# Row maxima of an attention kernel: one transfer between two SBUF tiles becomes a write to HBM and a read back

## The chip, the cores and the metric

The kernel runs on one core of one Trainium2 chip. The metric is device time of one execution in microseconds (us), lower is better. A core has TensorE (PE, with its weight loads PEld), VectorE (DVE), ScalarE (ACT), GpSimd (POOL) and SyncE (SP). Each engine runs its own instruction stream in order and waits on semaphores for the others. SP computes nothing here: it issues nearly all DMAs, one after the other.

## The reference, cut to what matters

16 batches of 256 tokens of width 128 go through a windowed cross-attention with 16 heads of width 8, and then through a top-2 mixture of 8 experts.

```python
x = x + _L0_xattn_ref(_layernorm(x), ctx_1024, ctx_1024, ...)   # q, k, v, o weights and biases
x = x + _L0_ffn_ref(_layernorm(x), router_w, w1, w2)
# attention, of each batch and head:
q = apply_rope(q) * d ** (-0.5)
k = apply_rope(k)
scores = jnp.einsum('bhqd,bhqwd->bhqw', q, k_win)      # each query sees 65 keys: itself and 64 before
m = jnp.max(scores, axis=-1, keepdims=True)
e = jnp.exp(scores - m)
denom = jnp.sum(e, axis=-1, keepdims=True)
ctx = jnp.einsum('bhqw,bhqwd->bhqd', e / denom, v_win)
# experts: softmax over 8, top 2, at most 1281 tokens an expert
h = jax.nn.silu(jnp.einsum('ech,ehf->ecf', buf, w1))
out_buf = jnp.einsum('ecf,efh->ech', h, w2)
```

## The kernel before, in words

The program has two parts. The first, up to about 335 us of the span, does attention and routing for the 16 batches, and ends with the scatter of each token's row into per-expert queues in HBM. The second runs the 8 experts over those queues.

The first part is a software pipeline written out by hand. `steps` calls, on every engine, `body(k, par, pair)` for k = -4 to 17 (k = 2 to 9 as a hardware loop). In one step the engines work on several batches: normalisation of batch k+4 and projection of k+3, scores by query of batch k+1 and the first unit of k+2, scores by key, exponentials and weighted values of batch k, output projection of k-1, routing of k-2.

Each batch's scores are computed twice. **Scores by query** (`scores_by_query`, 8 units a batch) put queries on partitions, so that DVE can take row maxima over keys (line 874, tile `maxima`). **Scores by key** (`scores_by_key`, also 8 units) put keys on partitions, which is what the product with the values wants, and they must come out with the maximum already subtracted. For that, minus the maximum of every query is an extra pair of rows (high and low bf16 part) in the packed query operand `q_pack`, against rows of ones in `k_pack`. The way of the maxima is:

- DVE splits them into two bf16 parts (`max_parts`, lines 885 and 888), for heads 0 to 7 (half 0) and heads 8 to 15 (half 1);
- PE transposes them (line 553), ACT copies the result to `maxT[half]`, 32 partitions x 128 values of bf16, 8 KB (line 756, semaphore `mt_s`);
- SP moves `maxT[half]` to partitions 49 and 50 of `q_pack` (function `maxima`, line 369, semaphore `m_packed0` or `m_packed1`);
- PE's `scores_by_key` waits for `m_packed0` ahead of unit 0 of batch k, and for `m_packed1` ahead of unit 4.

The rest of `q_pack` and `k_pack` comes through HBM: POOL makes the third bf16 part of rotated q and k (line 1301, semaphore `part3`), SP writes all parts to `q_scratch` and `k_scratch` (`parts_out`, lines 339 and 344, six DMAs, 768 KB), and reads them back in four quarters (`pack`, lines 357 and 359, the first of them after `scr_w`, the landing of all six).

On SP a step k stands in this order: `pack(k+1, 3)`, `parts_out(k+2)`, `maxima(k, half 1)`, `pack(k+2, 0)`, loads of context and x, `maxima(k+1, half 0)`, `pack(k+2, 1)`, the store of `base` (line 389), the load of `xres`, `pack(k+2, 2)`.

On POOL a step is one series: base and tags (lines 1281, 1282), a power for the first norm (1287), the sum of q and k after rotation (1295, waits for DVE's line 978), two subtractions (1298, 1301), a power for the second norm (1305, waits for DVE's line 939), and from k = 2 four indirect DMAs (1249) that scatter the rows of batch k-2.

Matmuls in helpers are recorded under line 451, so PE's rows go by tiles: `bank<-q_pack,k_pack` with 8 in a row is one unit of scores by key, `bank<-k_pack,q_pack` one of scores by query, `bank<-xcT,wts` a projection. In a steady step, the four groups of scores by key after the row `bank<-xcT,wts 128x256 x4` of q begin with unit 4.

Of the kernel before, what the change touches and what calls it, by code (L numbers as in the profile page):

```python
# [35 lines left out]
P = 128  # L36
# [47 lines left out]
def build(nc, x, ctx_in, weights, col_bias, row_bias, consts, consts16, q_rows, k_rows, w1, w2, out):  # L84

    scr_q = nc.dram_tensor("q_scratch", [2, MASK_ROW, HEADS * TOKENS], BF16).ap()
    scr_k = nc.dram_tensor("k_scratch", [2, FLAG_ROW, HEADS * TOKENS], BF16).ap()
    queues = nc.dram_tensor("queues", [EXPERTS * QUEUE + 4 * TOKENS, ROW], F32).ap()

    es = ExitStack()  # L90
    with es:
# [99 lines left out]
        S = {}  # L191
        for name in """consts_in masks_in pack_rows_in masks_made vbias_mm obias_s x_in c_in bias_s bias_made init_made spare_made init_out dump_out v_ones counted half_set
            stats1_s mv1_s var1_s rstd1_s xn1_s xt_mm xct_s q_mm k_mm roped_q roped_k qk_s part1 rest_s part2 part3
            scr_w packed0 packed1 packed2 packed3 a_mm max_s mparts mt_mm mt_s m_packed0 m_packed1 v_mm v_s b_mm prob_s pv_mm csb_s
            ct_mm rec_s norm_s ctxt_mm ctxt_s y_mm xr_in x1_s stats2_s mv2_s var2_s rstd2_s xn2_s
            tags_set rowcopy_s base_s tok_s base_out0 base_out1 xn2t_mm xn2t_s logit_mm top_s exp_gate gate_s both_s prefix_mm ranked
            router indexed xs_cleared past_dve past_pool past_sp scattered0 scattered1
            xs_in vacant_s tags_s w_in w_hi w_lo xt2_mm xt_hi xt_lo up_mm silu_s h_hi h_lo down_mm yt_s yt_mm ys_s added0 added1 added2""".split():
            S[name] = sem(name)
# [25 lines left out]
        def apart(eng, name):  # L225


            eng.sem_inc(S[name], 1)
# [47 lines left out]
        def _(sp):  # L276
# [86 lines left out]
            def maxima(j, par, half):  # L363

                if not on(j):
                    return
                after(sp, "mt_s", 2, j, half + 1)
                apart(sp, "past_sp")
                sp.dma_start(q_pack[par][MAX_ROWS:MAX_ROWS + 2, 8 * half:8 * half + 8, :].rearrange("p h t -> p (h t)"),
                             maxT[half][:]).then_inc(S[f"m_packed{half}"], 16)  # L370

            def body(k, par, pair):
# [6 lines left out]
                maxima(k, par, 1)  # L379
# [5 lines left out]
                maxima(k + 1, other, 0)  # L385
                pack(k + 2, par, 1)
                if on(k - 2):
                    after(sp, "base_s", 1, k - 2)
                    sp.dma_start(out[bass.ds((k - 2) * TOKENS, TOKENS), :].rearrange("(t p) c -> p t c", p=P),
                                 base[par][:]).then_inc(S[f"base_out{par}"], 16)  # L390
                if on(k):
# [341 lines left out]
        def _(act):  # L733
# [17 lines left out]
            def copy_maxima(j, half):  # L751
# [3 lines left out]
                after(act, f"m_packed{half}", 16, j - 1)  # L755
# [645 lines left out]
```

## Time and profile before

| | |
|---|---|
| median of 3 runs | 548.71 us (547.39 to 551.64) |
| the profiled execution, its own time | 548.71 us |
| its span, first to last instruction | 546.7 us (2.0 us lie around it) |
| busy PE, DVE, ACT, POOL | 75%, 62%, 48%, 63% of the span |
| mean granted TensorE clock | 0.89 of full speed |
| DMA `q_pack<-maxT` | 32 issues of 8.0 KB |

The profile is one execution. Its page sums up the whole span; the trace behind it can be asked for stretches. Busy shares are means over two parts with different limits, so that a change in the first part has to be read from the timelines of that part.

### The profile page before, as it was taken

Reading aid. Unit: us, or ns where it says so; the run is one execution under the profiler, and the core shown is the slowest. Engines: PE = TensorE matmul, PEld = TensorE weight load, DVE = VectorE, ACT = ScalarE, POOL = GpSimd, SP = SyncE. Lnnn points to the kernel's source line nnn. Section 1 sums busy time; section 2 is a strip of 40 time slices with the busy share of each in tenths; the row PEclk is TensorE's granted clock in tenths of the full one; section 3 lists DMA queues with packets and bytes.
Section 4 is the critical chain, followed back from the end, with each engine's and each line's share of the span. In section 5 each row is a group of like instructions: output and inputs, shape, how many; then the busy total and the mean of one; then the engine's idle time right before and its main releaser. Section 6 shows DMA issues by size and latency. Waiting matters only on the chain.

```text
span 546.7 us, 16515 instructions
## 1 busy us (share of the span) xinstructions
PE 408.4 (75%) x5570; PEld 321.4 (59%) x5570; DVE 340.3 (62%) x1055; ACT 262.4 (48%) x578; POOL 344.4 (63%) x289
## 2 busy tenths in 40 slices
PE   3463589889999898899998610899887977989300
PEld 2243367667777677677677510688676866867200
DVE  4784377878898787897877521577563655635200
ACT  1111256545555545555555301788765856657000
POOL 7442033477767777767765873048778787787784
PEclk9996789999999999999999755799988989789755
DMA  9996777588888778798883445236455454432332
GB/s 184 224 232 169 187 204 195 160 180 178 189 184 197 162 181 174 153 200 187 183 167 43 55 81 114 78 66 119 66 108 89 65 82 64 76 34 27 32 29 19
DMA packets 89039, 70.24 MB, mean 128 GB/s; under 512 B 9120, under 2 KB 75936, under 8 KB 88480
## 3 DMA queue, kind: packets, MB, share of 16 engines
q1 hardware_dynamic: 68000, 60.09, 41.7%
q0 software_dynamic: 20992, 9.53, 19.4%
q8 instruction: 28, 0.46, 0.4%
q14 instruction: 19, 0.16, 0.1%
HBM read 38.85 MB, written 30.74 MB: 127 GB/s over the span
## 4 chain that ended last, share of the span: by engine, by line
POOL 26%; issue 16%; DMA 5%; PE 5%; SPq 1%; ACT 1%; DVE 1%; POOLq 0%; ACTq 0%; DVEq 0%
POOL out L1325 17%; POOL queues L1249 6%; PE bank L451 4%; DMA out<-ys,row_token 3%; POOL base L1281 1%; DMA xs<-queues 1%; DMA queues<-rows,index 1%; PE bank L670 1%; DMA q_pack<-maxT 0%; POOL parts L1301 0%; POOL rest L1298 0%; SPq L344 0%; DVE xTp L1135 0%; DVE ys L1184 0%; SPq L339 0%
## 5 line engine op out<-in xcount | busy, mean ns | idle before, releaser
L1325 POOL DMA_INDIRECT out<-ys,row_token x88 | 139.1, 1580 | 67.8 <-DVE ys L1184 31.7
L1249 POOL DMA_INDIRECT queues<-rows,index x64 | 100.6, 1572 | 19.7 <-issue 19.4
L874 DVE TENSOR_REDUCE maxima<-bank 128x4 f32<-128x512 f32 x128 | 87.0, 683 | 33.2 <-PE bank L451 31.7
L742 ACT ACTIVATE probs<-bank 128x512 f32<-128x512 f32 x128 | 76.4, 597 | 52.4 <-PE bank L451 51.6
L451 PE MATMUL bank<-xTp,w1p 128*128 128x512 f32 (+1 forms) x288 | 73.7, 413 | 12.3 <-DVE xTp L1135 12.1
L451 PEld LDWEIGHTS bank<-xTp,w1p 128*128 128x128 f32 x288 | 55.1, 217 | 25.0 <-issue 8.3
L451 PE MATMUL bank<-k_pack,q_pack 128*64 128x128 bf16 x1024 | 54.8, 232 | 16.6 <-DMA k_pack<-k_scratch 15.1
L845 ACT ACTIVATE hid<-bank 128x512 f32<-128x512 f32 (+1 forms) x96 | 53.8, 561 | 27.0 <-PE bank L451 26.5
L451 PE MATMUL bank<-q_pack,k_pack 128*128 128x64 bf16 x1024 | 53.0, 196 | 14.8 <-DMA q_pack<-maxT 14.1
L1207 DVE TENSOR_TENSOR hidp<-hid,hidp 128x512 fp32r<-128x512 f32 (+1 forms) x96 | 55.5, 601 | 12.7 <-ACT hidp L849 11.7
L451 PE MATMUL bank<-hidp,w2p 128*128 128x512 f32 (+1 forms) x288 | 62.8, 368 | 0.5 <-DVE hidp L1207 0.5
L1184 DVE TENSOR_TENSOR ys<-bank,row_gate 128x512 f32<-128x512 f32 (+1 forms) x24 | 14.4, 601 | 74.2 <-DMA out<-ys,row_token 73.3
L451 PE MATMUL bank<-probs,v_sb 128*32 128x64 f32 x2048 | 56.0, 226 | 4.9 <-ACT csb L749 3.8
L849 ACT ACTIVATE hidp<-bank 128x512 fp32r<-128x512 f32 (+1 forms) x96 | 54.3, 566 | 0.0
L451 PEld LDWEIGHTS bank<-q_pack,k_pack 128*128 128x128 bf16 x1024 | 37.7, 99 | 27.5 <-DMA q_pack<-maxT 15.5
L451 PEld LDWEIGHTS bank<-hidp,w2p 128*128 128x128 f32 x288 | 48.0, 194 | 7.7 <-issue 0.8
L1295 POOL TENSOR_TENSOR qk<-straight,turned 128x512 f32<-128x512 f32 x16 | 22.2, 1390 | 45.6 <-DVE turned L978 31.1
L451 PEld LDWEIGHTS bank<-k_pack,q_pack 128*64 128x64 bf16 x1024 | 34.1, 113 | 25.4 <-issue 8.9
L451 PEld LDWEIGHTS bank<-probs,v_sb 128*32 128x32 f32 x2048 | 35.5, 110 | 17.6 <-issue 10.5
L451 PE MATMUL bank<-xcT,wts 128*128 128x256 f32 x128 | 41.4, 456 | 5.4 <-ACT xcT L773 5.4
L451 PEld LDWEIGHTS bank<-xcT,wts 128*128 128x128 f32 x128 | 25.3, 217 | 11.8 <-issue 5.6
L1287 POOL TENSOR_TENSOR rstd<-var,half_neg 128x2 f32<-128x2 f32 x16 | 16.5, 1032 | 22.8 <-DVE var L911 22.7
(113 smaller groups left out, 662.6 us busy)
## 6 DMA issues: line engine op xcount, KB each, us to landing
k_pack<-k_scratch SPq DMA_DIRECT2D x64, 192.0 KB, 3.9
q_pack<-q_scratch SPq DMA_DIRECT2D x64, 128.0 KB, 3.2
queues<-empty SPq DMA_DIRECT2D x8, 682.5 KB, 7.4
xs<-queues SPq DMA_DIRECT2D x8, 650.0 KB
q_scratch<-parts SPq DMA_DIRECT2D x16, 192.0 KB
k_scratch<-parts SPq DMA_DIRECT2D x16, 192.0 KB
xin<-in_x SPq DMA_DIRECT2D x16, 128.0 KB, 3.1
cin<-in_ctx SPq DMA_DIRECT2D x16, 128.0 KB
```

Source lines behind the costliest of these rows:

```text
L451: return nc.tensor.matmul(o, l, r, start=start, stop=stop)
L670: last = nc.tensor.transpose(xt[:, col:col + n], xs[par][0:n, t, 0:DIM], ident[0:n, 0:n])
L742: nc.scalar.activation(probs[u % 2][:], bb[u % 2][:], ACT.Exp).then_inc(S["prob_s"], 1)
L845: nc.scalar.activation(hid[s][:, f, 0:CHUNKS[c]], up[f][:, 0:CHUNKS[c]], ACT.Silu).then_inc(S["silu_s"], 1)
L849: nc.scalar.activation(hidp[s][:, 0, f, 0:CHUNKS[c]], up[f][:, 0:CHUNKS[c]], ACT.Silu).then_inc(S["h_hi"], 1)
L874: v.reduce_max(maxima[par][:, 4 * hg:4 * hg + 4, i2], ab[u % 2][:].rearrange("p (h c) -> p h c", c=P), AX).then_inc(S["max_s"], 1)
L1184: ins = v.tensor_tensor(ys[s][:, 0:m, :], yt[:, 0:m * DIM].rearrange("p (t c) -> p t c", c=DIM), row_gate[par][:, t0:t0 + m].unsqueeze(2). ...
L1207: v.tensor_tensor(hidp[s][:, 1, f, 0:CHUNKS[c]], hid[s][:, f, 0:CHUNKS[c]], hidp[s][:, 0, f, 0:CHUNKS[c]].bitcast(F32), ALU.subtract).then ...
L1249: g.indirect_dma_start(queues, bass.IndirectOffsetOnAxis(ap=index[par][:, n:n + 1], axis=0), rows[par][:, n // TILES, n % TILES, :], None, ...
L1287: g.tensor_tensor(rstd1[:], var1[:], half_neg[:], ALU.pow).then_inc(S["rstd1_s"], 1)
L1295: g.tensor_tensor(qk[:], straight[:], turned[:], ALU.add).then_inc(S["qk_s"], 1)
L1325: g.indirect_dma_start(out, bass.IndirectOffsetOnAxis(ap=row_token[par][0:n, t:t + 1], axis=0), ys[s][0:n, col // P, :], None, compute_op= ...
```

## The change

The 8 KB of a half no longer go from `maxT` to `q_pack` in one DMA. A new HBM tensor `maxima_scratch` stands between. `maxima_out` writes `maxT[half]` there (32 rows of 256 bytes), `maxima_in` waits on SP until that write has landed (semaphore `mscr_w`) and reads it back as 2 rows of 4096 bytes into partitions 49 and 50. For half 1 the two stand one behind the other. For half 0 a `pack` and the store of `base` stand between them. ACT's copy into `maxT` waits for the write of the batch before in place of the landing in `q_pack`.

```diff
+    scr_m = nc.dram_tensor("maxima_scratch", [2, 2, 2, 16 * P], BF16).ap()
...
-            def maxima(j, par, half):
+            def maxima_out(j, par, half):
 
                 if not on(j):
                     return
                 after(sp, "mt_s", 2, j, half + 1)
                 apart(sp, "past_sp")
+                after(sp, f"m_packed{half}", 16, j - 2)
+                sp.dma_start(scr_m[par, half].rearrange("s (r q) -> (s r) q", q=P), maxT[half][:]).then_inc(S["mscr_w"], 16)
+
+            def maxima_in(j, par, half):
+
+                if not on(j):
+                    return
+                after(sp, "mscr_w", 32, j, 16 * half + 16)
                 sp.dma_start(q_pack[par][MAX_ROWS:MAX_ROWS + 2, 8 * half:8 * half + 8, :].rearrange("p h t -> p (h t)"),
-                             maxT[half][:]).then_inc(S[f"m_packed{half}"], 16)
+                             scr_m[par, half]).then_inc(S[f"m_packed{half}"], 16)
 
             def body(k, par, pair):
...
-                maxima(k, par, 1)
+                maxima_out(k, par, 1)
+                maxima_in(k, par, 1)
                 pack(k + 2, par, 0)
...
-                maxima(k + 1, other, 0)
+                maxima_out(k + 1, other, 0)
                 pack(k + 2, par, 1)
                 if on(k - 2):
                     after(sp, "base_s", 1, k - 2)
                     sp.dma_start(out[bass.ds((k - 2) * TOKENS, TOKENS), :].rearrange("(t p) c -> p t c", p=P),
                                  base[par][:]).then_inc(S[f"base_out{par}"], 16)
+                maxima_in(k + 1, other, 0)
...
                 after(act, "mt_mm", 2, j, half + 1)
-                after(act, f"m_packed{half}", 16, j - 1)
+                after(act, "mscr_w", 32, j - 1, 16 * half + 16)
```

On SP in the loop, around half 1 of batch k, before (DMAs are named out<-in; `ISA` rows are waits and register work of the loop):

```order
L344 DMA k_scratch<-parts 128x256
L212 ISA
L369 DMA q_pack<-maxT 2x16x128 [waits mt_s]
L212 ISA
L212 ISA [waits scr_w]
L357 DMA q_pack<-q_scratch 64x1024 [waits b_mm]
L359 DMA k_pack<-k_scratch 48x2x1024
```

And the same place after the change, with lines of the changed file:

```order
L345 DMA k_scratch<-parts 128x256
L213 ISA
L213 ISA [waits mt_s]
L371 DMA maxima_scratch<-maxT 32x128 [waits m_packed1]
L378 DMA q_pack<-maxima_scratch 2x2048 [waits mscr_w]
L213 ISA
L213 ISA [waits scr_w]
L358 DMA q_pack<-q_scratch 64x1024 [waits b_mm]
```

The first `pack` of batch k+2 now stands behind SP's wait for the write and behind the second DMA.

On SP in the loop, around half 0 of batch k+1, before:

```order
L285 DMA xin<-in_x 128x2x128
L212 ISA
L369 DMA q_pack<-maxT 2x16x128 [waits mt_s]
L212 REGISTER_ALU
L357 DMA q_pack<-q_scratch 64x1024 [waits b_mm]
L359 DMA k_pack<-k_scratch 48x2x1024
L389 ISA [waits base_s]
L389 DMA out<-base 128x2x128
```

And after the change:

```order
L371 DMA maxima_scratch<-maxT 32x128 [waits m_packed0]
L213 REGISTER_ALU
L358 DMA q_pack<-q_scratch 64x1024 [waits b_mm]
L360 DMA k_pack<-k_scratch 48x2x1024
L399 ISA [waits base_s]
L399 DMA out<-base 128x2x128
L213 ISA
L378 DMA q_pack<-maxima_scratch 2x2048 [waits mscr_w]
L407 ISA [waits x1_s,xr_in]
```

Here the read moved past one quarter's two DMAs and past the wait for `base_s`. PE, DVE, ACT and POOL run the same instructions in the same order; on ACT one semaphore has another name.

## Rows read from the trace of the kernel before

**Rows 1.** Stretches 64:71 and 82:89: busy PE, PEld, DVE, ACT, POOL, PEclk, DMA.

```profile
64.00:71.00 7.00, 6.28 (x84) 4.50 (x84) 4.16 (x9) 1.94 (x4) 1.27 (x1) 0.50 0.51 137
82.00:89.00 7.00, 6.72 (x151) 5.07 (x153) 5.05 (x13) 4.08 (x8) 2.43 (x2) 1.00 0.57 154
```

**Rows 2.** Waits of PE, 60 to 130 us: who for whom, us in total, times, longest.

```profile
PE bank L451 <- DMA q_pack<-maxT: 11.3, 4, 6.1
```

**Rows 3.** Waits of PE, 130 to 310 us.

```profile
PE bank L451 <- DMA q_pack<-maxT: 2.8, 4, 1.1
```

**Rows 4.** Timeline of SP, 28 to 112 us: start, duration (us), DMA.

```profile
62.66 0.72 SPq L369 DMA_DIRECT2D q_pack<-maxT  x1
...
80.19 0.69 SPq L369 DMA_DIRECT2D q_pack<-maxT  x1
81.71 0.47 SPq L357 DMA_DIRECT2D q_pack<-q_scratch  x1
```

**Rows 5.** Timeline of PE, 28 to 120 us; in brackets idle time before, and releaser.

```profile
64.72 0.61 PE L451 MATMUL bank<-q_pack,k_pack 128*128 128x64 bf16 x8 [6.06 <-DMA q_pack<-maxT]
...
82.28 0.41 PE L451 MATMUL bank<-q_pack,k_pack 128*128 128x64 bf16 x8 [1.56 <-DMA q_pack<-maxT]
...
116.28 0.41 PE L451 MATMUL bank<-q_pack,k_pack 128*128 128x64 bf16 x8 [2.15 <-DMA q_pack<-maxT]
```

**Rows 6.** Timeline of POOL, 60 to 90 us.

```profile
68.95 1.27 POOL L1295 TENSOR_TENSOR qk<-straight,turned 128x512 f32<-128x512 f32 x1 [10.98 <-DVE turned L978]
...
85.19 1.27 POOL L1295 TENSOR_TENSOR qk<-straight,turned 128x512 f32<-128x512 f32 x1 [5.39 <-DVE turned L978]
```

**Rows 7.** Timeline of SP, 150 to 185 us, of step 6.

```profile
160.66 0.70 SPq L369 DMA_DIRECT2D q_pack<-maxT  x1
162.55 0.49 SPq L357 DMA_DIRECT2D q_pack<-q_scratch  x1
...
165.67 0.69 SPq L369 DMA_DIRECT2D q_pack<-maxT  x1
...
167.87 0.42 SPq L389 DMA_DIRECT2D out<-base  x1
```

**Rows 8.** Timeline of PE, 150 to 185 us, of step 6 and the start of step 7.

```profile
163.60 0.41 PE L451 MATMUL bank<-q_pack,k_pack 128*128 128x64 bf16 x8
...
164.28 1.13 PE L451 MATMUL bank<-xcT,wts 128*128 128x256 f32 x4
...
168.51 0.28 PE L451 MATMUL bank<-bias_rows,cst 96*128 96x256 bf16 x1 [0.56 <-DVE turned L978]
...
170.57 0.41 PE L451 MATMUL bank<-q_pack,k_pack 128*128 128x64 bf16 x8
170.97 0.41 PE L451 MATMUL bank<-k_pack,q_pack 128*64 128x128 bf16 x8
```

**Rows 9.** Timeline of DVE, 150 to 185 us, of step 6.

```profile
167.58 0.48 DVE L978 SCALAR_TENSOR_TENSOR straight<-bank,cbias,cst 128x256 f32<-128x256 f32 x1
...
172.68 0.67 DVE L874 TENSOR_REDUCE maxima<-bank 128x4 f32<-128x512 f32 x1
```

**Rows 10.** Timeline of POOL, 132 to 190 us: line 1305 ahead of the scatter.

```profile
157.43 0.70 POOL L1305 TENSOR_TENSOR rstd<-var,half_neg 128x2 f32<-128x2 f32 x1
...
173.80 0.70 POOL L1305 TENSOR_TENSOR rstd<-var,half_neg 128x2 f32<-128x2 f32 x1
```

**Rows 11.** Chain of work that ended last, 240 to 285 us: start, us, what.

```profile
259.38 2.50 DMA q_pack<-maxT
```

**Rows 12.** Timeline of POOL, 240 to 335 us, of step 13.

```profile
282.36 0.72 POOL L1305 TENSOR_TENSOR rstd<-var,half_neg 128x2 f32<-128x2 f32 x1 [3.02 <-DVE var L939]
```

**Rows 13.** Timelines of SP and of PE, 240 to 330 us, step 13.

```profile
273.61 0.68 SPq L369 DMA_DIRECT2D q_pack<-maxT  x1
...
275.83 0.41 PE L451 MATMUL bank<-q_pack,k_pack 128*128 128x64 bf16 x8
```

**Rows 14.** Page and DMA view: issues, KB each, median us from issue to landing.

```profile
q_pack<-q_scratch SPq DMA_DIRECT2D x64, 128.0 KB, 3.2
```

More of the change, by code:

```diff
@@ L193, in build @@
             stats1_s mv1_s var1_s rstd1_s xn1_s xt_mm xct_s q_mm k_mm roped_q roped_k qk_s part1 rest_s part2 part3
-            scr_w packed0 packed1 packed2 packed3 a_mm max_s mparts mt_mm mt_s m_packed0 m_packed1 v_mm v_s b_mm prob_s pv_mm csb_s
+            scr_w packed0 packed1 packed2 packed3 a_mm max_s mparts mt_mm mt_s mscr_w m_packed0 m_packed1 v_mm v_s b_mm prob_s pv_mm csb_s
             ct_mm rec_s norm_s ctxt_mm ctxt_s y_mm xr_in x1_s stats2_s mv2_s var2_s rstd2_s xn2_s
```

## The prediction

> **What bounds the kernel now.** I read the waits of PE first, because the maxima end in `q_pack` and PE is the only reader. From 60 to 130 us PE waits 11.3 us for `q_pack<-maxT`, in four waits [rows 2]. These are unit 4 of scores by key in steps 0 to 3, of which the timeline shows 6.06, 1.56 and 2.15 us; the fourth is 11.3 less these, 1.53 us [rows 5]. From 130 to 310 us four such waits sum to only 2.8 us [rows 3]. So the one DMA ends PE's wait in the first four steps, and is about level with other work afterwards.
>
> The timelines say why. In step 1 SP issues `q_pack<-maxT` at 80.19 us, right behind the six scratch writes, and PE starts unit 4 at 82.28 [rows 4, 5]: the hop takes 2.09 us from start of issue to use. After unit 4 PE makes the projection of k, DVE rotates it, and POOL, idle for 5.39 us, starts the sum at 85.19 [rows 6]. POOL's third part releases SP's next scratch writes, behind which the next maxima stand. In these steps the loop is POOL, SP, DMA, PE, DVE, POOL, and the hop is a link of it.
>
> From step 3 on POOL also has four indirect DMAs in each step. Its line 1305 stands at 157.43 and at 173.80 us [rows 10], a period of 16.37 us, in which POOL hardly waits. PE now reaches unit 4 early, and waits for DVE's rotation further on (0.56 us at 168.51, rows 8). Near the end the scatter is still there but there is less to normalise and rotate: in step 12 the chain of work that ended last goes through this DMA, 2.50 us [rows 11], and in step 13 POOL waits 3.02 us for DVE's line 939, which follows PE [rows 12].
>
> **The change, the hop itself.** One hop becomes two, with an SP wait between. What the old hop took is known: 2.09 us in step 1, and 2.06 us in step 0, from 62.66 to 64.72 [rows 4, 5]. No row shows an 8 KB write to HBM, nor a read of two rows of 4 KB.
>
> The write: it stands where the old DMA stood, behind 768 KB of scratch writes. SP waits for those to land before it issues the first `pack`, at 81.71 in step 1 and at 162.55 in step 6, that is 1.52 and 1.89 us after the maxima DMA's start [rows 4, 7]. The old hop needed 2.06 to 2.09. I take the write to land 2.0 us after its start; 1.5 is the low end, from the row of 81.71. The read: the nearest rows are the old hop with the same 8 KB, 2.06, and `q_pack<-q_scratch`, a read from HBM of 128 KB, 3.2 us [rows 14]. The size is that of the old hop, so I take 2.05; ends 1.5 (as fast as the fastest write) and 3.2. Old hop 2.06, new way 2.0 + 2.05 = 4.05 and 0.05 for SP's wake: **an exposed unit 4 starts 2.05 us later**, between 0.95 (1.5 + 1.5 + 0.05 - 2.1) and 3.2 (2.0 + 3.2 + 0.05 - 2.06).
>
> **What else it adds.** SP issues two DMAs more in a step. At 0.69 us each [rows 4] that is up to 1.4 us of a 16.4 us step. The one for half 1 stands in a stretch in which SP waited anyway for the scratch writes: free from 161.36, first `pack` at 162.55 [rows 7]. That `pack` now starts at 160.66 + 2.0 + 0.05 + 0.7 = 163.4, 0.85 us later; its reader, PE's last unit of scores by query of the step, stands at 170.97 [rows 8], so it costs nothing. The read of half 0 stands behind one quarter and the `base` store: in step 6 the write goes out at 165.67 + 0.85 = 166.5, SP is past the `base` store at about 169.2 (167.87 + 0.42 + 0.85), the write has landed by then, and the read lands at 169.2 + 2.05 = 171.3. PE wants it at 170.57 [rows 7, 8]. So PE starts step 7 0.7 us late, but unit 4 of that step waits for half 1 in any case, and the two delays do not add. ACT's new wait is for something that lands earlier than the old: nothing. The two waits of `maxima_out` on batch j-2 are long over: nothing.
>
> **Where it is exposed: steps 0 to 3.** PE's waits are the rows of the DMA itself, so the whole 2.05 goes into the loop. In step 0 the read of half 0 also sits on SP's busy way to the maxima of half 1: another 0.7, up to 1.3 with the wait for its write; I take 0.85. Sum: 4 x 2.05 + 0.85 = **9.05 us**.
>
> **Where it is covered: steps 4 to 11.** In step 6 the write lands with the scratch writes at about 162.6, the read at 162.6 + 0.05 + 2.05 = 164.7, and unit 4 had started at 163.60 [rows 7, 8]: 1.1 us late. There are two covers. The projection of k ends at 164.28 + 1.13 = 165.41, and DVE takes it at 167.58 because it waits for POOL [rows 8, 9]: 2.17 us. And from unit 4 to DVE's last maximum of the step: PE's wait of 0.56, and the 1.30 us between the end of PE's unit (170.97 + 0.41) and DVE's start at 172.68 [rows 8, 9]: 1.86 us. Behind that DVE reaches line 939 and POOL its line 1305, which has no room. 1.1 is less than 1.86, so this step costs nothing; if the cover were gone it would be 1.1. Four of the eight steps have a wait of PE for the DMA already, 2.8 us with step 12's [rows 3]; there unit 4 comes late against POOL, the lateness is nearly 2.05 and the cover is thinner by the wait itself. I take 0.5 us for each of four: **2 us**, between 0 and 8 (each of the eight steps losing 1.0).
>
> **The end: steps 12 and 13.** Step 12 is on the chain [rows 11]: 2.0. Step 13: unit 4 starts at 275.83 without a wait, 2.22 us after its DMA's start at 273.61, which is hardly more than the old hop; POOL's idle 3.02 us behind it [rows 12, 13] says that PE and DVE set the pace: 2.0. In steps 14 and 15 the transpose comes early enough that I count nothing. **4 us.** The expert part is untouched.
>
> **Sum.** 9.05 + 2 + 4 = 15.05 us on the profiled execution's 548.71, which is also the median: 563.8, and I say **564.0 us**, 2.8% more.
>
> **The rivals.**
>
> (a) *The clock.* After PE's idle 6.06 us, the granted clock is 0.50 of full from 64 to 71 us, the level of 1.2 GHz; from 82 to 89, after 1.56 us of idleness, it is 1.00, 2.4 GHz [rows 1, 5]. From unit 4 to POOL's sum it takes 68.95 - 64.72 = 4.23 us at the low level and 85.19 - 82.28 = 2.91 at the high one [rows 5, 6]: 1.3 us more. With the new hop PE's waits in steps 1 to 3 become 3.6 to 4.2 us long, and later ones 2 to 3. If that is long enough for the clock to fall, 3 to 6 steps lose up to 1.3 each: 4 to 8 us more, 568 to 572. For it speaks that the waits double; against it that the drop may begin after the critical stretch. The Trainium skill, TensorE: Matmul & The Clock Gate, Part 1, says that an idle array falls to 1.2 GHz; it would give this case, and the rows of step 0 agree.
>
> (b) *The cover fails.* If the late half 0 and the late half 1 together leave PE without room, each of eight steady steps loses about 1.0 beyond what is counted: 563.8 + 6 = 570. Against it stand the two covers above, 1.86 and 2.17.
>
> (c) *Little or nothing.* If both the write and the read are at the fast end, 0.95 a step, six exposed steps give 5.7, the steady steps nothing: 554.4. With part of step 0 hidden by the writes of empty queues, it is within 1%.
>
> (d) *Faster.* The old hop wrote 32 pieces of 256 bytes to two partitions; the new read brings two pieces of 4096 bytes. If the old hop's time is mostly its pieces, so that write and read together take less than 2.06 us, 1.03 each, the wait shrinks. At 0.7 each the eight waits of 14.1 us in all [rows 2, 3] lose 0.6 each, 5 us, and the time is 544. It decides from 1.03 us a hop; the scratch writes alone need 1.52 us until they have landed [rows 4], which speaks against it. The Trainium skill, DMA: Bandwidth & Descriptors, in its section on why a DMA increments its semaphore by 16, says that the number of DMA engines is the largest that divides the slowest dimension of both sides. By that rule the old DMA, with 2 rows on one side, ran on two engines, the write runs on sixteen and the read on two; the write would be shorter than the old hop, and the read not. The same page, Anatomy of one DMA, puts a fixed part of about 2.0 us on a DMA, by which two hops cannot beat one and the sum would be the one above.
>
> **How the numbers follow.** Forecast 0.55 (559 to 568), (a) 0.22, (b) 0.08, (c) 0.12, (d) 0.03. Three runs of the same kernel lie between 547.39 and 551.64, so that 1%, 5.5 us, is about what tells a difference from none. Slower by over 1%, above 554.2: forecast, (a), (b) and a little of (c): 0.88. Same: most of (c), 0.09. Faster, below 543.2: 0.03. The range takes in both ends of the hop: low, six exposed steps at 1.0, 555; high, six at 3.0 with the 8 us of a failed cover or of the clock less what is counted, 576.
>
> **What would show it.** In the profile after: waits of PE for `q_pack<-maxima_scratch` of 3.5 us or more in steps 1 to 3; POOL's lines 1305 still 16.4 us apart in steps 6 to 9; the scatter's first DMA about 7 us later (steps 0 to 2); the start of the expert part 15 us later and its length unchanged; PEclk at 0.5 behind the longer waits only if (a) holds. It is wrong if the write or the read takes much else than 2 us, if POOL's period grows in every step, or if the waits of steps 0 to 3 turn out not to be on the path.

## The result, and the profile after

The changed kernel takes 571.14 us in the median (567.39 to 572.34, four runs) against 549.29 (547.39 to 551.64, four runs) for the kernel before: a ratio of 1.037, 95% interval 1.033 to 1.042. It is **slower by 3.7%**. 564.0 was forecast, 571.14 lies within the range and 7 us above the forecast. Ratios here and below compare the means of executions in the chip's faster state alone, for this one over more executions of the changed kernel than the four, so they can differ from the quotient of two medians.

The profiled execution took 574.74 us with a span of 572.7, so 26.0 us more than the one before. It is itself 3.6 us above the median. The readings below account for its 26.0 us; the medians lie 21.9 apart.

Nearly all of it is lost in the first part. From unit 4 of batch 15 to the end of the span it is 246.7 us before and 247.2 after.

The waits of PE, first from 60 to 140 us, then from 140 to 335, answer to [rows 2, 3]:

```profile
PE bank L462 <- DMA q_pack<-maxima_scratch: 14.1, 5, 5.7
```

```profile
PE bank L462 <- DMA q_pack<-maxima_scratch: 16.9, 11, 4.5
```

Early the sum grew little, from 11.3 to 14.1 us. Later it grew from 2.8 us in four waits to 16.9 in eleven. All waits of before are ahead of unit 4; those of after are ahead of unit 0 too. The DMA that was level with other work in the steady steps is now what PE waits for in nearly every step.

Timeline of SP in step 1 and step 6 of the kernel after: start, duration, DMA. They answer to [rows 4, 7].

```profile
82.67 1.65 SPq L371 DMA_DIRECT2D maxima_scratch<-maxT  x1
85.96 0.25 SPq L378 DMA_DIRECT2D q_pack<-maxima_scratch  x1
...
164.99 0.23 SPq L378 DMA_DIRECT2D q_pack<-maxima_scratch  x1
...
172.95 0.34 SPq L371 DMA_DIRECT2D maxima_scratch<-maxT  x1
175.38 0.25 SPq L378 DMA_DIRECT2D q_pack<-maxima_scratch  x1
```

Timeline of PE, steps 1 and 6, which answers to [rows 5, 8]; the second row is unit 0, the others unit 4.

```profile
87.55 0.41 PE L462 MATMUL bank<-q_pack,k_pack 128*128 128x64 bf16 x8 [2.71 <-DMA q_pack<-maxima_scratch]
...
166.58 0.40 PE L462 MATMUL bank<-q_pack,k_pack 128*128 128x64 bf16 x8 [1.20 <-DMA q_pack<-maxima_scratch]
...
177.16 0.41 PE L462 MATMUL bank<-q_pack,k_pack 128*128 128x64 bf16 x8 [1.63 <-DMA q_pack<-maxima_scratch]
```

In step 6 the write starts at 172.95, the read at 175.38 (2.43 us later), and PE uses it at 177.16 (1.78 later): 4.21 us, where the old hop's row at 160.66 and PE's at 163.60 are 2.94 apart. Half 0 is late as well: PE waits for it at 166.58. Before, half 0 was issued 2.8 to 5.7 us ahead of its use and PE never waited for it.

The timeline of POOL, line 1316 ahead of the scatter (1305 before, [rows 10]):

```profile
168.44 0.70 POOL L1316 TENSOR_TENSOR rstd<-var,half_neg 128x2 f32<-128x2 f32 x1
185.53 0.70 POOL L1316 TENSOR_TENSOR rstd<-var,half_neg 128x2 f32<-128x2 f32 x1
201.94 0.70 POOL L1316 TENSOR_TENSOR rstd<-var,half_neg 128x2 f32<-128x2 f32 x1
218.31 0.70 POOL L1316 TENSOR_TENSOR rstd<-var,half_neg 128x2 f32<-128x2 f32 x1
234.72 0.70 POOL L1316 TENSOR_TENSOR rstd<-var,half_neg 128x2 f32<-128x2 f32 x1
251.78 0.70 POOL L1316 TENSOR_TENSOR rstd<-var,half_neg 128x2 f32<-128x2 f32 x1
271.48 0.70 POOL L1316 TENSOR_TENSOR rstd<-var,half_neg 128x2 f32<-128x2 f32 x1
```

The distances are 17.09, 16.41, 16.37, 16.41, 17.06 and 19.70 us. In some steps POOL still sets the old 16.4, in others something else is longer.

**Where the 26 us went.** I cut each step at three points of the timelines: from PE's start of unit 4 to the end of POOL's third part (`parts`), from there to SP's start of the next maxima DMA of half 1 (the write, after), and from there to PE's next unit 4 ("the way"). The three add up to the step's period. Step k is counted here from unit 4 of batch k-1 to unit 4 of batch k. Sums, before and after, in us:

| stretch | unit 4 to third part | third part to DMA | the way | lost |
|---|---|---|---|---|
| start to unit 4 of batch 0 | | | | 4.3 |
| steps 1 to 3 | 26.7, 28.2 | 18.0, 15.1 | 6.9, 13.3 | 5.0 |
| steps 4 to 11 | 77.7, 71.9 | 29.3, 31.8 | 22.4, 33.8 | 8.2 |
| steps 12, 13 | 18.2, 16.5 | 7.3, 8.3 | 4.8, 11.0 | 5.6 |
| steps 14, 15 | | | | 2.5 |
| the rest | | | | 0.5 |

The first of the three is 8.2 to 8.3 us at its shortest (7.95 in the two kernels below whose maxima come earliest). In steps 5 to 11 before it was 9.92 on average: that is the cover, 1.6 us. It is there because POOL's line 1287 stands behind the scatter, and DVE waits for it ahead of the rotation of k, as in this row of DVE's timeline of the kernel before:

```profile
167.06 0.60 DVE L916 TENSOR_SCALAR xn<-xin,mv,rstd 128x128 f32<-128x128 f32 x2 [1.45 <-POOL rstd L1287]
```

In steps 4 to 11 the way grew by 1.4 us a step, SP's stretch by 0.3, and the first stretch gave back 0.7. The loss is uneven: of the 8.2 us, 1.9 come in step 4, 2.3 in step 6 and 4.0 in step 11, and the other five steps together lose nothing.

The kernel before has the full clock from 71 to 306 us. In the kernel after it fell behind four of PE's waits. Windows of the kernel after that begin at or near unit 4 of batches 1, 3 and 13: busy PE, PEld, DVE, ACT, POOL, PEclk, DMA share, GB/s.

```profile
88.00:92.00 4.00, 4.00 (x46) 2.53 (x44) 2.43 (x6) 1.70 (x3) 1.05 (x1) 0.58 0.80 205
125.60:130.60 5.00, 4.99 (x74) 3.59 (x74) 2.71 (x7) 2.04 (x5) 1.17 (x1) 0.66 0.70 175
298.90:303.90 5.00, 4.96 (x86) 3.90 (x86) 2.13 (x7) 2.37 (x6) 0.00 (x0) 0.52 0.76 168
```

PE had waited 2.71, 2.60 and 4.48 us. From unit 4 to the third part it took 9.64 and 9.74 us behind batches 1 and 3, where the kernel before took 8.19 and 8.26 at full clock: 1.5 us each. Behind batch 13 there is no third part to measure to; the step is 15.3 us long and was 13.0. The fourth fall, a granted clock of 0.50 from 252.5 to 255.9 us, the level of 1.2 GHz, came behind a wait of only 1.72 us, for half 0 of batch 11. It lies behind the third part, and ahead of the next unit 4 PE still waited 1.20 us for the maxima, so I count nothing for it. So the clock's part is 2.9 us that can be read, and at most 2.3 more.

### The profile page after: what moved, and what is told of

Same layout as the page of the kernel before. It is cut to its first block, busy times and chain, and to the rows that moved or that the text cites. A ratio compares the mean times of both kernels' runs of the same rounds, so it can differ in the third digit from the quotient of the medians.

```text
span 572.7 us, 16559 instructions
## 1 busy us (share of the span) xinstructions
PE 410.8 (72%) x5570; PEld 321.5 (56%) x5570; DVE 345.2 (60%) x1055; ACT 262.9 (46%) x578; POOL 344.1 (60%) x289
## 4 chain that ended last, share of the span: by engine, by line
POOL 25%; issue 18%; DMA 7%; PE 6%; SPq 3%; DVE 1%; ACT 1%; POOLq 0%; ACTq 0%; DVEq 0%
POOL out L1336 16%; POOL queues L1260 6%; PE bank L462 5%; DMA out<-ys,row_token 3%; DMA maxima_scratch<-maxT 1%; SPq L345 1%; SPq L340 1%; DMA q_pack<-maxima_scratch 1%; DMA xs<-queues 1%; POOL base L1292 1%; POOL parts L1312 1%; POOL rest L1309 1%; DMA queues<-rows,index 1%; PE bank L681 0%; ACT parts L810 0%
## 5 line engine op out<-in xcount | busy, mean ns | idle before, releaser
L462 PE MATMUL bank<-xTp,w1p 128*128 128x512 f32 (+1 forms) x288 | 71.6, 403 | 13.4 <-DVE xTp L1146 13.4
L462 PE MATMUL bank<-q_pack,k_pack 128*128 128x64 bf16 x1024 | 54.9, 199 | 34.3 <-DMA q_pack<-maxima_scratch 32.8
L462 PEld LDWEIGHTS bank<-xTp,w1p 128*128 128x128 f32 x288 | 53.8, 213 | 25.4 <-issue 8.3
L462 PE MATMUL bank<-k_pack,q_pack 128*64 128x128 bf16 x1024 | 56.1, 236 | 15.6 <-DMA k_pack<-k_scratch 15.6
L462 PEld LDWEIGHTS bank<-q_pack,k_pack 128*128 128x128 bf16 x1024 | 39.1, 101 | 48.6 <-DMA q_pack<-maxima_scratch 32.5
L462 PE MATMUL bank<-probs,v_sb 128*32 128x64 f32 x2048 | 57.6, 231 | 7.8 <-ACT csb L760 4.9
L462 PEld LDWEIGHTS bank<-hidp,w2p 128*128 128x128 f32 x288 | 46.8, 188 | 7.8 <-issue 0.8
L462 PE MATMUL bank<-xcT,wts 128*128 128x256 f32 x128 | 42.9, 469 | 5.7 <-ACT xcT L784 5.7
```

The lines of the kernel that those rows point to most:

```text
L462: return nc.tensor.matmul(o, l, r, start=start, stop=stop)
```

## The experiments

Three questions: which half costs, whether it is lateness of the maxima or something that SP does, and whether the clock has a part. The ratios compare with runs of the kernel before on the same chip.

**Half 1 alone, and half 0 alone.** The other half keeps the direct DMA, and only the lines of `body` on SP are shown.

```diff
-                maxima_out(k + 1, other, 0)        # half1_only
+                maxima(k + 1, other, 0)
...
-                maxima_in(k + 1, other, 0)
```

```diff
-                maxima_out(k, par, 1)              # half0_only
-                maxima_in(k, par, 1)
+                maxima(k, par, 1)
```

> Half 1 of the maxima goes through HBM as in the changed kernel, half 0 in one DMA as before. Theory A (the round trip delays unit 4 of scores by key, which half 1 feeds, and nothing else counts): nearly the whole loss, 567 to 571 us. Rival B (the half 0 read, queued behind a pack and the base store, and SP's blocked queue carry the loss): at most 560 us, since half of the extra DMAs and the moved read are gone.

> Half 0 through HBM as in the changed kernel, half 1 in one DMA as before. Theory A: 549 to 552 us, about the time before, since unit 0 had 3 to 5 us between the landing and its use. Rival B: 560 us or more.

Half 1 alone: 567.06 us (563.08 to 569.68), ratio 1.028 (1.020 to 1.036). Half 0 alone: 565.13 (560.99 to 566.43), 1.025 (1.017 to 1.033). Half 0 was to cost nothing, and it costs nearly as much. Together they cost 3.7%, less than the sum of 5.3%. Where they cost differs. In steps 5 to 11 half 1 alone has a period of 16.93 us, nearly that of the change (17.15), and half 0 alone 16.31, hardly more than before (16.24). Of the 16.4 us that the profile of half 0 alone has lost, 3.7 lie in step 4 and 9.3 in steps 12 to 15. PE's waits in that profile, from 40 to 340 us:

```profile
PE bank L470 <- DMA q_pack<-maxima_scratch: 13.9, 11, 2.3
...
PE bank L470 <- DMA q_pack<-maxT: 10.0, 5, 3.9
```

In the timelines of SP and PE, batch 14, the write goes out at 290.03 and the read only at 294.54. SP is through with the store of `base` at 292.05 and then stands for 2.5 us, as the read waits for the write to land, and all that stands behind it waits too:

```profile
290.03 0.35 SPq L380 DMA_DIRECT2D maxima_scratch<-maxT  x1
...
291.63 0.42 SPq L407 DMA_DIRECT2D out<-base  x1
294.54 0.24 SPq L387 DMA_DIRECT2D q_pack<-maxima_scratch  x1
294.97 0.40 SPq L415 DMA_DIRECT2D xres<-in_x  x1
...
296.13 0.41 PE L470 MATMUL bank<-q_pack,k_pack 128*128 128x64 bf16 x8 [1.96 <-DMA q_pack<-maxima_scratch]
```

**The write, or the direct DMA, ahead of the scratch writes.**

```diff
+                maxima_out(k, par, 1)              # write_early; direct_early: maxima(k, par, 1), in before
                 parts_out(k + 2, par, 0)
                 parts_out(k + 2, par, 1)
-                maxima_out(k, par, 1)
```

> The changed kernel with the write of half 1 issued ahead of the six scratch writes in place of behind them; its read stays where it was. The write then lands while SP issues the scratch writes. Theory A: the first half of the round trip is hidden, the read lands 1.6 us after its issue where the single DMA needed 2.06, so 547 to 552 us. Rival B: half 0 and SP's queue are as in the changed kernel, 565 us or more. A third way: the SP wait for the maxima ahead of the scratch writes delays them in every step, which gives over 571 us.

> The kernel before with the single DMA of half 1 issued ahead of the six scratch writes in place of behind them. Theory A says that this DMA is on the path in steps 0 to 3 (waits of 6.1, 1.6, 1.5 and 2.1 us) and 12: all but the first go, 4 to 8 us less than before, 541 to 545 us. Rival: what releases the scratch writes comes later than the maxima or no earlier, so that the loop is as long with or without this wait: 549 us, or more if the scratch writes get later.

With the early write: 571.37 us (570.12 to 575.6), ratio 1.040 (1.033 to 1.048), no better than the change. With the early direct DMA: 556.51 (550.43 to 559.32, ten runs), 1.006 (1.001 to 1.011), not the gain that was expected. There PE's waits only changed their place:

```profile
PE bank L451 <- DMA k_pack<-k_scratch: 33.0, 21, 8.0
...
PE bank L451 <- DMA q_pack<-maxT: 2.3, 4, 1.5
```

Before, the waits for `k_pack` were 8.4 us in two. So the maxima and the packs stand behind one another on SP, and here moving the one ahead made the other late. In the early write the read still stands behind the six scratch writes: the way grows from 4.21 to 6.61 us on average in steps 5 to 11, and the stretch before it shrinks from 4.05 to 1.62, which comes to the same.

**SP held, with the direct DMAs kept.** The write to HBM and SP's wait for it are added to the kernel before, for both halves and at the places of the changed kernel; nothing is read. The cut shows half 1.

```diff
                 maxima(k, par, 1)
+                maxima_out(k, par, 1)
+                maxima_in(k, par, 1)     # only the wait for the write
```

> The kernel before, with its single DMAs of the maxima, and on top of them the changed kernel's two writes to HBM and SP's two waits for them at the same places; nothing is read back. Theory C (SP being held for the write delays the packs and loads queued behind it): a large part of the loss, 558 us or more. Theory D (what costs is that the maxima themselves arrive later, at unit 0 and at unit 4, and the covers are thin): near the time before, 550 to 555 us.

572.87 us (568.41 to 573.19), ratio 1.032 (1.026 to 1.039). The way is as short as before (2.98 against 2.76 us), but the stretch from POOL's third part to the maxima DMA grew from 3.56 to 5.46. Theory D, by which nothing but a longer way of the maxima costs, is out. The run also has longer issues on SP than the change (of the direct DMA and the write, 0.70 and 0.40 us, against 0.34 and 0.25 of the two in the change), so it says that a held SP is enough for such a loss, and not how much of the change's own loss it is.

**The same writes, and SP doesn't wait.**

```diff
                 maxima(k, par, 1)
+                maxima_out(k, par, 1)    # no wait on SP; half 0 likewise
```

> The kernel before, with its direct DMAs kept, and right behind each of them the same 8 KB is also written to HBM, in the form of the changed kernel. Nobody reads it, and SP does not wait for it; only ACT's next copy does, a step later. SP's issue grows by two writes of about 0.34 us a step. Theory C (what costs is that SP is held by the WAIT for the write): 549 to 556 us, and PE waits for q_pack<-maxT as before. Rival G (what costs is the write itself, its issue on SP or its traffic among the scratch writes): 565 us or more. In between, 557 to 564, both have a part.

559.51 us (558.49 to 561.25), ratio 1.014 (1.004 to 1.023). The result lies between the theories: of the 3.2% (2.6 to 3.9) of the run above, 1.4% (0.4 to 2.4) come with the two small writes alone, and the rest, 1.8% by the middle values, with SP's wait. The stretch to the maxima DMA is 5.03 us here. In the early steps two writes of 0.34 to 0.40 us meet an SP with hardly a gap: in the kernel before, the scratch writes of batches 1 to 6 start 0.5 to 9.3 us after POOL's third part, with 0.4 to 0.6 us between them and SP's DMA ahead of them. In the steady steps there is one, of 0.8 to 2.2 us ahead of the scratch writes of batches 8 to 15, and the writes use it up: counted from the direct DMA of half 1, SP issues the first pack at 2.83 us in place of 2.30, as it waits for the scratch writes, and the last at 11.17 in place of 10.11 (means of steps 5 to 11). Whether it is the issue of the writes or their traffic that moves the first pack, no run separates.

**Staging in SBUF** in place of HBM.

```diff
-                sp.dma_start(scr_m[par, half].rearrange("s (r q) -> (s r) q", q=P), maxT[half][:])
+                sp.dma_start(stage[par][half][:], maxT[half][:])
...
-                             scr_m[par, half])
+                             stage[par][half][:])
```

> The changed kernel with two SBUF tiles a half in place of the HBM scratch: the same two DMAs and waits, no HBM. Theory D (two serial transfers, whatever lies between): 567 to 572 us, as the changed kernel. Rival E (a write to HBM lands later than one to SBUF, since it queues behind the 768 KB of scratch writes to HBM; the write to landing took 1.5 to 4.2 us in the changed kernel): 552 to 562 us.

587.69 us (583.69 to 593.31), ratio 1.065 (1.057 to 1.074). Both expectations missed: without HBM it is slower still. First the two DMAs of half 0, batch 7, in the timeline of SP, then the waits of SP and of PE from 40 to 340 us:

```profile
183.09 0.55 SPq L371 DMA_DIRECT2D stage<-maxT  x1
185.67 0.71 SPq L378 DMA_DIRECT2D q_pack<-stage  x1
```

```profile
SPq L378 <- DMA stage<-maxT: 44.3, 26, 4.1
...
PE bank L462 <- DMA q_pack<-stage: 43.0, 20, 7.4
```

The two issues cost 1.26 us instead of 0.59, and SP's wait for the landing (44.3 us) is what it is for HBM (43.4 us in 25 in the changed kernel): here the landing isn't shorter with SBUF as its target. The way takes 5.25 us.

**PE kept busy in its waits**, to take the clock out.

```diff
+                after(pe, "prob_s", UNITS, j, u - 1)      # was behind the wait for m_packed
+                if isinstance(j, int) and ((u == 4 and j in (0, 1, 10, 11, 12, 13)) or (u == 0 and j in (11, 12))):
+                    for n in range(24 if u == 4 else 12):
+                        mm(bb[u % 2][:, 0:P], ident16, ones16)
                 if u % 4 == 0:
                     after(pe, f"m_packed{u // 4}", 16, j)
-                after(pe, "prob_s", UNITS, j, u - 1)
```

> The changed kernel, and PE runs 24 matmuls of 128 columns on constants ahead of its wait at unit 4 of batches 0, 1 and 10 to 13, and 12 ahead of unit 0 of batches 11 and 12, about 1.4 and 0.7 us at the full clock, inside waits of 1.2 to 5.7 us. Their results are overwritten by the real scores. Theory F (part of the loss is the granted clock that falls to half behind these waits, as at 88.7, 252.5 and 296.9 us of the changed kernel): fewer stretches at half clock and 3 us or more less than the changed kernel, 568 us or less. Rival: the clock falls all the same or its fall costs nothing, 571 us or a little more.

575.38 us (571.18 to 577.52), ratio 1.037 (1.030 to 1.045), that of the change itself. Windows of this kernel behind unit 4 of batch 1, where PE was kept busy, and of batch 2, where it wasn't and waited 5.76 us:

```profile
88.30:93.30 5.00, 4.95 (x97) 3.67 (x101) 3.32 (x7) 2.98 (x6) 1.27 (x1) 1.00 0.63 167
110.00:115.00 5.00, 4.95 (x54) 3.54 (x55) 2.23 (x6) 1.74 (x4) 0.74 (x1) 0.54 0.52 154
```

Behind batch 1 the clock stayed up, and unit 4 to the third part took 8.18 us where the changed kernel took 9.64: the 1.5 us are the clock's. But it fell behind batches 2 and 4 instead, and behind 13 all the same, where a wait of 2.83 us was left. So the total says nothing on its price.

**The direct DMAs on ACT's queue**, which frees SP of two issues in the kernel before.

```diff
-                maxima(k, par, 1)                  # SP; and maxima(k + 1, other, 0)
...
                 nc.scalar.copy(maxT[half][:], m1[0:32, 0:64].bitcast(BF16)).then_inc(S["mt_s"], 1)
+                after(act, "mt_s", 2, j, half + 1)
+                nc.scalar.dma_start(q_pack[par][MAX_ROWS:MAX_ROWS + 2, ...], maxT[half][:])
```

> The kernel before, with the single DMA of the maxima issued by ACT right behind its copy, on ACT's own DMA queue, in place of SP. It stands behind no scratch write in its queue. Theory A (this arrival is on the path in steps 0 to 3 and near it later): PE's waits of 14.1 us for it go, and the time is 540 to 546 us. Rival, from the early direct DMA that gave nothing: these waits only hide waits for what else comes late, the packs from HBM, and ACT loses some 0.7 us twice a step to the issue: 549 to 556 us.

554.04 us (550.19 to 558.98, ten runs), ratio 1.004 (1.000 to 1.008). PE waits 0.8 us for the maxima, and the time is the same: the packs (14.8 us in five waits) and ACT's copy of sums (17.5 in 14) take their place.

**The reads of the changed kernel on ACT's queue.**

```diff
-                maxima_in(k, par, 1)               # SP; and maxima_in(k + 1, other, 0)
...
                 copy_maxima(k + 1, 0)              # ACT
+                maxima_in(k, par, 1)
...
                 exponentials(k, par, 7)
+                maxima_in(k + 1, 1 - par, 0)
```

> The changed kernel, its round trip through HBM kept, but the two reads, and the waits for the writes to land, are moved from SP's queue to ACT's: that of half 1 stands behind the first unit of ACT's later copy, that of half 0 behind the last exponentials of the step. SP issues the two writes and is never held. Theory C (held SP is the bulk): 552 to 560 us. Rival A (the longer way of the maxima to PE is the bulk): 565 us or more, PE's waits for q_pack<-maxima_scratch still near 33 us. A third outcome, 561 to 564, or more than 571 with ACT late, says that both matter, or that ACT can't hold the wait either.

612.06 us (610.05 to 615.54), ratio 1.112 (1.100 to 1.123). My expectation of 552 to 560 was far off, and the run is the third outcome that it named. SP no longer waits for the writes, yet each step takes 20.09 us. Rows of one step, in the timelines of SP, ACT and PE:

```profile
181.63 0.34 SPq L371 DMA_DIRECT2D maxima_scratch<-maxT  x1
...
186.32 0.25 ACT L757 COPY maxT<-bank 32x128 bf16<-32x128 bf16 x1 [1.04 <-PE bank L554]
186.34 0.23 ACTq L763 DMA_DIRECT2D q_pack<-maxima_scratch  x1
...
188.82 0.41 PE L452 MATMUL bank<-q_pack,k_pack 128*128 128x64 bf16 x8 [2.39 <-DMA q_pack<-maxima_scratch]
```

ACT reaches the read only behind the next half's copy, 4.7 us after the write's start. The way is 7.13 us on average in steps 5 to 11, 4.4 more than before, and the period 3.85 more.

**The first pack ahead of the read**, in the changed kernel.

```diff
-                maxima_in(k, par, 1)
                 pack(k + 2, par, 0)
+                maxima_in(k, par, 1)
```

> The changed kernel with one line moved: SP issues the first pack of batch k+2 ahead of the read of half 1, so that the pack does not stand behind SP's wait for the maxima's write, and the read comes 0.7 to 1.2 us later. Theory C (held SP): 565 to 570, a little faster than the changed kernel, as only one of the queued DMAs is freed. Theory A (the way of the maxima to PE is the bulk): 577 to 585, 13 exposed steps times 0.5 to 1.1 us slower. Neither: within 1% of the changed kernel, as the pack waits for scratch writes that land with the maxima's write anyway.

613.81 us (606.68 to 616.14), ratio 1.114 (1.102 to 1.126). Both theories were too low, though the one by lateness has the direction. SP and PE, step 6:

```profile
188.21 0.33 SPq L371 DMA_DIRECT2D maxima_scratch<-maxT  x1
190.62 0.45 SPq L358 DMA_DIRECT2D q_pack<-q_scratch  x1
191.13 0.58 SPq L360 DMA_DIRECT2D k_pack<-k_scratch  x1
191.76 0.28 SPq L378 DMA_DIRECT2D q_pack<-maxima_scratch  x1
...
195.01 0.41 PE L462 MATMUL bank<-q_pack,k_pack 128*128 128x64 bf16 x8 [2.94 <-DMA q_pack<-maxima_scratch]
```

The read starts 3.55 us after the write instead of 2.4, and takes 3.25 us to its use instead of 1.7, with 320 KB of a pack just ahead of it. The way is 6.52 us, the period 19.33.

**The direct DMA behind the first pack**, in the kernel before: lateness alone, with no added DMA and no added wait.

```diff
-                maxima(k, par, 1)
                 pack(k + 2, par, 0)
+                maxima(k, par, 1)
```

> The kernel before with one line moved: the direct DMA of the maxima of half 1 is issued behind the first pack, not ahead of it. No write to HBM, no added DMA, no wait of SP that it did not have; only the maxima reach PE later. The first pack waits 1.9 us for the scratch writes and its two issues take 1.1, so the way from where the DMA stood to PE's unit 4 grows from 2.8 to 5.5 (if the DMA still takes 2.1 behind a pack) or 6.5 us (if it takes 3.1, as the read did in the run before). Theory L (the loop: period in steps 4 to 11 = 8.9 from unit 4 to POOL's third part, 3.5 to the maxima DMA, and the way to PE, and never under 16.24): a period of 17.9 to 18.9 us, 585 to 605 us in all. Rival S (SP's queue alone is what costs, not the lateness of the maxima): SP is never held longer than before, so 549 to 556 us.

608.68 us (607.46 to 612.26), ratio 1.104 (1.096 to 1.111), a little above theory L's 585 to 605 (the table below says why) and far from rival S's 549 to 556. Step 6 in the timelines of SP and PE:

```profile
186.83 0.45 SPq L357 DMA_DIRECT2D q_pack<-q_scratch  x1
187.33 0.58 SPq L359 DMA_DIRECT2D k_pack<-k_scratch  x1
188.12 0.71 SPq L369 DMA_DIRECT2D q_pack<-maxT  x1
...
191.10 0.41 PE L451 MATMUL bank<-q_pack,k_pack 128*128 128x64 bf16 x8 [2.54 <-DMA q_pack<-maxT]
```

From POOL's third part to PE's unit 4 it is 10.38 us here against 6.32 before, 4.06 more, and the period is 19.80 against 16.24, 3.56 more. So late maxima of half 1 alone slow every step, by all that goes beyond the cover.

The three parts side by side, means of steps 5 to 11, the period of unit 4 from step 4 to 11:

| kernel | unit 4 to third part | third part to DMA | the way | period |
|---|---|---|---|---|
| before | 9.92 | 3.56 | 2.76 | 16.24 |
| after | 8.89 | 4.05 | 4.21 | 17.15 |
| half 1 alone | 9.43 | 3.49 | 4.02 | 16.93 |
| half 0 alone | 9.83 | 3.77 | 2.71 | 16.31 |
| write early | 8.41 | 1.62 | 6.61 | 16.65 |
| SP held | 8.80 | 5.46 | 2.98 | 17.24 |
| writes only | 8.65 | 5.03 | 2.95 | 16.63 |
| staging in SBUF | 8.89 | 3.87 | 5.25 | 18.01 |
| reads on ACT | 9.44 | 3.52 | 7.13 | 20.09 |
| first pack ahead of read | 9.41 | 3.41 | 6.52 | 19.33 |
| direct DMA late | 9.42 | 7.29 | 3.09 | 19.80 |

Before, the sum of the second and third is 6.32. At 7.5 to 8.3 (half 1 alone, writes only, after) the first is down to 8.6 to 9.4 and the period has begun to grow; beyond that every us counts. In the last three the first is 9.4 on average, not 8.3, and that is the clock. The late direct DMA shows it step by step; windows behind unit 4 of steps 5 and 6, and POOL's third part in each:

```profile
170.70:175.70 5.00, 4.96 (x53) 3.45 (x54) 2.13 (x6) 1.73 (x4) 0.73 (x1) 0.50 0.58 154
191.10:196.10 5.00, 5.00 (x99) 3.85 (x103) 4.02 (x12) 2.99 (x7) 1.27 (x1) 1.00 0.60 166
```

```profile
180.14 1.16 POOL L1301 TENSOR_TENSOR parts<-rest,parts 128x512 bf16<-128x512 f32 x1 [0.73 <-ACT parts L803]
...
198.21 1.16 POOL L1301 TENSOR_TENSOR parts<-rest,parts 128x512 bf16<-128x512 f32 x1 [0.73 <-ACT parts L803]
```

From unit 4 at 170.74 to the third part's end at 181.30 it takes 10.56 us with the clock at half, and from 191.10 to 199.37 it takes 8.27 at full. Without the clock theory L gives 10.38 + 8.27 = 18.65 for the period, within its 17.9 to 18.9; the measured 19.80 is the clock's 1.15 on top.

None of the twelve kernels beats the kernel before.

## Why the prediction was right, and which step was off

The direction and the main mechanism hold: two hops with a wait in place of one, and half 1 comes late. The size is too small. 15.05 us were added up; the medians lie 21.9 apart and the two profiled executions 26.0. The measured numbers below are those of the profiled executions, which the terms were worked on:

- *The hop.* Forecast: write 2.0, read 2.05, together 4.05 with SP's wake. Measured in steps 5 to 11: 2.51 from the write's start to the read's, 1.70 from there to the use, 4.21. The sum is right, the parts are not: the write took 1.3 to 4.2 us over all steps, the read was shorter than the old hop. The prediction's remark that by the number of DMA engines the write would be shorter than the old hop, and the read not, came out the other way round, with the write behind the scratch writes. The Trainium skill, DMA: Bandwidth & Descriptors, Anatomy of one DMA, puts most of a fixed 2.0 us into completion, and says that this can be surprisingly long where the target is HBM. That section describes DMAs issued from GpSimd, and these are SP's; here the write did take longer than the read, but the same write to SBUF kept SP waiting as long, 44.3 us against 43.4.
- *Steps 0 to 3.* Forecast 9.05, measured 9.3 (4.3 and 5.0). That the size holds is in part luck, as the shares don't: step 0 lost 4.3 where 2.9 was counted, since PE waited 1.81 us for half 0 too, and steps 1 to 3 lost 5.0, 1.5 of it by the clock, where 6.15 was counted. There the way grew by 6.4 us, but the stretch from the third part to the DMA, in which SP had been late before, gave back 2.9. PE's waits in steps 1 to 3 were 2.71, 1.60 and 2.60 us, not the 3.5 or more that were to show the mechanism.
- *Steps 4 to 11, "Where it is covered".* **This is the step that failed.** Forecast 2, measured 8.2. The lateness was estimated well (1.1 to 2.05 a step; the way grew by 1.4), but not what covers it. The step "so this step costs nothing" set it against 1.86 us; the cover was 1.6, of which 1.0 was used in steps 5 to 11, as the delays come unevenly: 4.0 us between write and read in step 11, 5.9 us from the third part to the write there, and no loss in steps 7 to 9. Step 4 had no cover at all before (8.26 us from unit 4 to the third part), and lost 1.5 more by the clock. The price of 0.5 us in each of four steps with a wait was also a miscount by one: of the four waits of [rows 3], three lie in steps 4 to 11 and the fourth in step 12. The direct DMA made late agrees with the size of the cover: 4.06 us later in each step, less 1.6, plus 1.15 by the clock, is 3.6, and the period grew by 3.56.
- *Half 0, "the two delays do not add".* For steps 5 to 11 this nearly holds: half 0 alone has a period of 16.31 us there, 0.07 more than before. For the whole it failed: half 0 alone costs 2.5%, most of it in step 4 and from step 12 on. It holds SP at its wait for the write, and what stands behind it, packs and then scratch writes, comes later. The two together cost less than their sum, so in part they do overlap.
- *"What else it adds".* The first pack's delay was said to cost nothing, because its reader on PE is far away. Reader and resource were confused: the packs are on time (PE waits 8.8 us in two for `k_pack`, 8.4 before), the queue isn't. SP held costs 3.2% with the way untouched, and two small writes that SP doesn't wait for cost 1.4%. The issues themselves were cheaper than forecast, 0.34 and 0.25 us against 0.69 each.
- *The end, steps 12 and 13.* Forecast 4, measured 5.6, and 2.5 more in steps 14 and 15, where nothing was counted. In step 13 SP waits 4.16 us between write (292.87) and read (297.03), and PE 4.48:

```profile
292.87 0.37 SPq L371 DMA_DIRECT2D maxima_scratch<-maxT  x1
297.03 0.25 SPq L378 DMA_DIRECT2D q_pack<-maxima_scratch  x1
...
298.94 0.61 PE L462 MATMUL bank<-q_pack,k_pack 128*128 128x64 bf16 x8 [4.48 <-DMA q_pack<-maxima_scratch]
```

- *Rival (a), the clock,* 568 to 572, had 0.22. Its mechanism is real and its price was nearly right: 1.3 us a step was said, 1.5 measured behind batches 1 and 3, with up to 2.3 more behind 13, so 3 to 5 us of the 26. The length of the wait alone doesn't tell when it falls: it fell behind 1.72 us (half 0 of batch 11) and not behind 2.33 (unit 4 of batch 12). It isn't the larger part, but the forecast should have had it in its sum.
- *Rival (b), the cover fails,* 570. This had 0.08. Its price came true, 1.0 us a step on average (8.2 in eight steps, of which 1.5 are the clock's in step 4), but not as it was told: late half 0 and late half 1 together weren't needed, as half 1 alone brings the period of steps 5 to 11 to 16.93 of the 17.15 us, and the loss sits in a few steps.
- *Rivals (c) and (d)* fell: from the write's start to PE's use it took 3.1 us at the least (step 2), where (c) needed about 3.05 in every step and (d) under 2.06.
- *The signs named ahead.* The scatter's first DMA came 6.8 us later (7 forecast), POOL's lines 1316 of steps 6 to 9 (185.53 to 234.72) are 16.4 us apart as forecast, and the expert part kept its length; it started 26 us later, not 15.

What stays open: what the clock costs behind batch 13, between nothing and 2.3 us; whether the write's issue or its traffic slows the queue; and the split of the rest of the 3.7% between lateness of half 1 and held SP. Each alone, by its own experiment, costs most of it (half 1 alone 2.8%, SP held 3.2%). As the queue and the way are links of one loop, they don't add up to a whole.

## What to carry to other kernels

Where several steps overlap, look for the loop that a transfer is a link of (here PE, DVE, POOL, SP's queue, DMA and PE again), add up its links, those that wait for something else at their shortest, and compare with the period: the difference (here 16.24 less 8.27 and 6.32, 1.6 us) was all the cover there was, whatever single idle times suggested, and uneven delays used only part of it. A wait on an engine that issues DMAs delays everything queued behind it (SP held: 3.2% with the way untouched), so ask of a nearly full queue when its next critical entry leaves, not whether each delayed transfer has a late reader. When two critical transfers share a queue, moving one ahead of the other changes which is late: of the six moves within SP's order or to ACT's queue none gained anything, and three cost 10 to 11% against the kernel before (reads on ACT, first pack ahead of the read, direct DMA late).

## What the runs showed of the hardware

- The issue on SP differed with the form of the 8 KB: 0.70 us for 32 rows of 256 bytes into two partitions, 0.55 from 32 partitions to 32, 0.34 from 32 partitions to HBM, 0.25 from HBM as two rows of 4096 bytes.
- From start of issue to PE's use, the read from HBM takes 1.6 us when nothing big stands just ahead, the direct DMA 2.06. Right behind the 320 KB of a pack they take 3.0 and 3.1 us on average in steps 5 to 11. The Trainium skill, DMA: Bandwidth & Descriptors, Queues, rings and completion order, has each DMA engine take its descriptors in ring order; by that rule a small DMA waits for the shares of the pack ahead of it, and these two runs agree.
- The write of 8 KB behind 768 KB of scratch writes let SP go on after 1.5 to 4.2 us, 2.5 on average in steps 5 to 11; the spread alone, 2.7 us, is larger than the old hop.
- The granted clock fell from 2.4 to 1.2 GHz behind waits of PE of 2.71, 2.60, 4.48 and 1.72 us, and stayed up behind one of 2.33. At the low level the same work from unit 4 to POOL's third part took 9.64 and 9.74 us in place of 8.19 and 8.26.
